# Rotary partner products moved from VectorE to a ScalarE copy and a GpSimd multiply

## The edit

For units 1 to 7 (v > 0) the odd products are no longer VectorE's. ACT copies WK into t2 unmultiplied, after slot 3's exponentials and ahead of the high part of the chunk before; GpSimd multiplies t2 by the sine table in place and then adds it to t1. The copy waits until the sum before it has read t2. Unit 0 keeps the old form.

```diff
@@ gpsimd
             def rotary_sum(v, i):
                 pool.wait_ge(wk_free, 8 * v + 2 * i + 2)
+                if v > 0:
+                    pool.tensor_tensor(out=t2[:, :], in0=t2[:, :], in1=sin[:, CH * (i % 2):CH * (i % 2) + CH],
+                                       op=ALU.mult).then_inc(sin_ok, 1)
+                    pool.wait_ge(sin_ok, 4 * (v - 1) + i + 1)
                 pool.tensor_tensor(out=t1[:, i % 3, :], in0=t1[:, i % 3, :], in1=t2[:, :],
                                    op=ALU.add).then_inc(s_ready, 1)
@@ scalar
+            def partner_copy(v, i):
+
+                act.wait_ge(wk_full, 8 * v + 2 * i + 2)
+                act.wait_ge(s_ready, 4 * v + i)
+                act.activation(t2[:, :], WK[:, :], ACT.Copy).then_inc(wk_free, 1)
...
+                        if k == 3 and s < 4 and not last:
+                            partner_copy(u + 1, s)
                         i = {(1, 3): 0, (2, 3): 1, (3, 3): 2, (4, 2): 3}.get((s, k))
                         if i is not None and not last:
                             high(u + 1, i)
@@ vector
                         q = PRODUCTS.get((s, k))
-                        if q is not None and not last:
+                        if q is not None and not last and q % 2 == 0:
                             rotate(u + 1, q, WK)
```

More of the change, by code:

```diff
@@ L272, in block_kernel @@
         s_ready = sem("s_ready")
+        sin_ok = sem("sin_ok")
         h_ready = sem("h_ready")
```

## What the kernel has to compute

```python
def _apply_rope(x, cos, sin):
    x1, x2 = halves of x
    rot = jnp.concatenate([-x2, x1], axis=-1)
    return x * cos + rot * sin
...
k_rope = _apply_rope(heads(x @ W_krope, 32), cos, sin)
q_rope = _apply_rope(heads(q_c @ W_qrope, 32), cos, sin)
scores = causal(q @ k.T * scale)          # 8 content features and 32 rotary ones
out = softmax(scores) @ v
x = x + out @ W_o
x = x + experts(layernorm(x))
```

## Baseline

| | before |
|---|---|
| time, median of 3 | 582.84 us |
| the profiled execution, its span | 590.04 us, 588.3 us |
| granted TensorE clock, mean | 0.917 |
| PE busy | 511.8 us (87%) |
| VectorE (DVE) busy | 380.2 us (65%) |
| ACT busy | 305.1 us (52%) |
| GpSimd (POOL) busy | 251.1 us (43%) |
| chain that ended last | PE 65%, DVE 14%, DMA 8%, issue 6%, ACT 3% |

### Profiler output for the unedited kernel

One profiled execution on the slowest core, in us unless ns is written; L12 is line 12 of the kernel. 1 busy time (PEld: TensorE's weight loads), 2 busy tenths in 40 slices (PEclk: granted clock), 3 DMA queues, 4 the chain that ended last, 5 costly groups with the idle time before them and its releaser, 6 DMA issues.

```text
span 588.3 us, 10184 instructions
## 1 busy us (share of the span) xinstructions
PE 511.8 (87%) x2770; PEld 315.3 (54%) x2770; DVE 380.2 (65%) x1106; ACT 305.1 (52%) x755; POOL 251.1 (43%) x426
## 2 busy tenths in 40 slices
PE   2999688999999998999798699989986869999990
PEld 1555344445545445545345353543433758999990
DVE  7351578688788687788377559977812445555663
ACT  2723146637747547548335553674752434666650
POOL 7342046355354353363163125377310025777451
PEclk9975589999999999999799899999977779999995
DMA  5059926807717527337506420657412001243123
GB/s 168 18 137 293 313 45 141 207 14 180 186 36 181 149 63 177 83 79 168 122 11 161 108 56 19 143 140 289 102 52 72 0 15 37 67 145 120 34 73 116
DMA packets 43447, 66.47 MB, mean 113 GB/s; under 512 B 14912, under 2 KB 27456, under 8 KB 43168
## 3 DMA queue, kind: packets, MB, share of 16 engines
q1 hardware_dynamic: 40384, 60.54, 39.9%
q0 software_dynamic: 2496, 5.13, 2.6%
q10 hardware_dynamic: 512, 0.13, 0.1%
HBM read 26.05 MB, written 16.95 MB: 73 GB/s over the span
## 4 chain that ended last, share of the span: by engine, by line
PE 65%; DVE 14%; DMA 8%; issue 6%; ACT 3%; SPq 3%; POOL 0%; ACTq 0%; DVEq 0%; POOLq 0%
PE bank L1408 13%; PE bank L1443 11%; PE bank L1429 9%; PE bank L1648 5%; PE bank L1336 5%; DVE m L1012 4%; DVE bank L1017 3%; DMA stack<-mrow 3%; PE bank L1640 3%; PE bank L1340 2%; ACT probs L787 2%; PE bank L1627 1%; DMA stack<-content 1%; PE bank L1452 1%; PE bank L1629 1%
## 5 line engine op out<-in xcount | busy, mean ns | idle before, releaser
L787 ACT ACTIVATE probs<-bank 128x512 f32<-128x512 f32 (+3 forms) x384 | 171.4, 492 | 142.9 <-PE bank L1429 140.6
L1408 PE MATMUL bank<-stack 120*128 120x512 f32 (+2 forms) x384 | 152.4, 406 | 18.2 <-DVE m L1017 8.0
L1429 PE MATMUL bank<-stack 121*128 121x512 f32 (+2 forms) x384 | 151.8, 423 | 6.3 <-DMA stack<-mrow 3.3
L676 POOL TENSOR_SCALAR_AFFINE_SELECT probs<-probs 128x128 f32<-128x128 f32 x256 | 72.3, 294 | 139.6 <-ACT probs L787 137.1
L1408 PEld LDWEIGHTS bank<-stack 120*128 120x128 f32 x384 | 74.9, 196 | 100.4 <-DVE m L1017 40.0
L1012 DVE TENSOR_REDUCE m<-bank 128x1 f32<-128x512 f32 x128 | 88.1, 688 | 19.8 <-PE bank L1408 19.1
L1429 PEld LDWEIGHTS bank<-stack 121*128 121x128 f32 x384 | 71.4, 193 | 52.1 <-ACT probs L787 30.8
L1017 DVE CUSTOM_DVE_ANT_0 bank<-bank,mask 128x128 f32<-128x128 f32 (+3 forms) x128 | 62.4, 506 | 35.1 <-PE bank L1408 34.3
L1443 PE MATMUL bank<-probs,vals 128*9 128x512 f32 (+3 forms) x768 | 82.0, 505 | 0.1
L1017 DVE CUSTOM_DVE_ANT_0 bank<-bank,mask,m 128x128 f32<-128x128 f32 (+3 forms) x128 | 71.0, 555 | 14.9 <-PE bank L1408 6.5
L1257 DVE TENSOR_TENSOR hid<-bank,sg 128x352 f32<-128x352 f32 x46 | 24.1, 524 | 35.0 <-ACT sg L904 27.8
(11 more groups left out here) (170 smaller groups left out, 736.6 us busy)
## 6 DMA issues: line engine op xcount, KB each, us to landing
stack<-rot_kh SPq DMA_DIRECT2D x64, 128.0 KB, 2.4
stack<-rot_qh SPq DMA_DIRECT2D x64, 128.0 KB, 2.4
stack<-content SPq DMA_DIRECT2D x16, 384.0 KB
stack<-rot_kl SPq DMA_DIRECT2D x32, 128.0 KB, 2.4
content<-probs SPq DMA_DIRECT2D x8, 512.0 KB, 5.4
stack<-rot_ql SPq DMA_DIRECT2D x32, 128.0 KB, 2.5
gu_in<-gate_up SPq DMA_DIRECT2D x8, 352.0 KB, 5.4
slot_x<-empty SPq DMA_DIRECT2D x4, 516.0 KB, 4.2
```

What stands on the lines that cost most here:

```text
L676: pool.affine_select(out=tri_p, in_=tri_p, compare_op=ALU.is_ge, fill=0.0, base=0, pattern=[[1, P]], channel_multiplier=-1).then_inc(maske ...
L787: act.activation(probs[c][:, j, p_off(c, kt):p_off(c, kt) + width], ST[(before(c, j) + kt) % len(ST)][:, at:at + width], ACT.Exp, scale=SC ...
L1408: pe.matmul(MX[n % len(MX)][:, 0:width], qs[p][0:QK, j, q0:q0 + P], ks[p][0:QK, j, k0:k0 + width], start=True, stop=True).then_inc(mx_done, 1)
L1429: pe.matmul(ST[n % len(ST)][:, 0:width], ks[p][0:QK + 1, j, P * kt:P * kt + P], qs[p][0:QK + 1, j, q0:q0 + width], start=True, stop=True). ...
```

## On the chip

The kernel now needs 2.3% more time.

The kernel takes 598.68 us (median of 4 runs, 595.06 to 601.31) against 584.21 us of the kernel before in the same comparison: 1.0229 times as long, 95% interval 1.0178 to 1.028, so 2.3% slower, or 13.4 us of the 584.21 us. The profiled execution after took 601.31 us, its span is 599.5 us, 11.2 us more than in that profile and 20.9 us more than in a second one taken later (578.6 us).

The account below looks back on a forecast made before the run. PE was taken to bound the changed stretch, VectorE close behind; 7 to 8 us of late scores over six of seven units, less 4 us of VectorE relief, gave 586.5 us, with 580 to 593 us 8 times in 10.

Parts of the forecast that it names:

- The wait of ACT: Last high part, item 4: the late sum holds ACT some 2.3 us; score banks hide about half, score about 1.2 us late.
- VectorE's relief: 28 sine multiplies, 19 us, leave VectorE; little on the path, about 4 us credited, mostly in the unit with routing work.
- The other way that the prediction named: Sine multiplies oftener on the path, ACT's wait in the banks' slack: half of 19 us back, 574 us; over 1% faster 0.13.
- The sum over the units: Score about 1.2 us late in six of the seven units, 7 to 8 us, less the 4 us credit: 586.5 us.
- The durations: Added work per piece: ACT's copy about 0.60 us, GpSimd's multiply about 1.28 us, 28 of each.

## Review

### Why the prediction was right about the wait and wrong about the size

**The main cause.** The partner product's way grew from one VectorE multiply and one GpSimd sum to ACT copy, GpSimd multiply, GpSimd sum, with a high and a low part of the chunk before queued in between. The kernel lost 2.3% (1.0229, interval 1.0178 to 1.028), and about half of it or more is the order: with ACT's high part taken ahead of the copy, all work kept, the ratio was 1.0071; with GpSimd's last sum taken ahead of the low part before it, 1.011; with both, 1.0087. The rest comes with GpSimd's multiplies: with ACT's high part first and the multiplies left out, ACT's copies kept, the ratio was 0.9966 (0.9919 to 1.0013). ACT's 28 copies of 0.597 us cost nothing that these runs show.

**The wait of ACT: right.** The prediction had the last chunk's sum end so late that ACT stands some 2.3 us in front of the last high part in item 4 (the fifth of a unit's eight) and a score starts 1.2 us late. Measured: 1.90 us in unit 3, and item 4 of units 1 to 4 longer by 1.11 to 1.13 us. In both changed orders item 4 went back to 5.14 us.

**VectorE's relief: about right as a size.** The prediction credited 4 us for 28 sine multiplies. With the multiply cut to 8 columns, and nothing given to ACT and GpSimd, the kernel gained 0.54%, 3.2 us. So this credit is not what made the sum too low. The other way that the prediction named, half of 19 us won back, was put at 574 us (582.84 less 9.5 is 573.3) and did not come.

**The sum over the units: wrong.** This is the step that failed. The prediction counted a score 1.2 us late in six of the seven units, 7 to 8 us, took the 4 us off and ended the bill there, at 586.5 us, where the time is 598.68 us. ACT did stand 1.3 to 1.9 us in all seven units, but item 4 grew by the 1.1 us in four of them only, 4.5 us together; in unit 5 it kept its 8.84 us. And two terms were put at nothing, without a reason, both of GpSimd's added time: what comes later behind item 4, and what VectorE's routing loses beside GpSimd.

The first is the lateness behind item 4. The last low part ended 6.6 us after item 4's start instead of 4.4 us, and the copies into the next unit's operand stack wait for it. The next unit's first row maximum comes 9.6 us after item 4's start in most units before. In unit 1 the third load landed at 8.56 us before and at 11.63 us after, PE waited for it, and items 5 to 7 took 2.3 us more. Of the five profiles with the low part at 5.3 us (either or both orders changed, or the copy on VectorE) four still show unit 1 longer by 2.1 to 2.6 us; in the four with it at 4.4 us (two of the kernel before, the shorter sine multiply, and no multiply on GpSimd) the first row maximum had no such wait in unit 1. The landing itself varies: issued at 6.6 us, the third load landed at 9.16 us in one profile and at 10.67 us in another. The kernel before had about a microsecond in hand for that in unit 1, and the change spent it. In unit 3 the kernel before stood in the same place for 1.42 and 0.81 us, its third load landing at 11.11 and 10.50 us, so this wait is not the change's alone.

The second is unit 6, whose VectorE also does the routing, and where the prediction looked for most of its 4 us. Unit 6 took 52.3 us after, and 54.5 and 55.6 us in the two profiles of the kernel in which VectorE copied and GpSimd multiplied, against 49.9 and 49.7 us before. The 32 VectorE instructions of the routing took 9.1 us in both profiles before, 11.0 us after, 11.5 us in those two profiles, and 9.2 us without the multiplies. One that reads two SBUF operands and meets GpSimd's elementwise work can last about as long as that: 1.31 us instead of 0.22 us. Two of the 32 did so before as well (1.16 and 1.02 us). Where PE comes to need what is behind them it stands: 1.67 us in item 4 of unit 6 after, 0.76 us before. It need not: with ACT's high part first, with GpSimd's order kept or changed, the 32 took 9.95 and 10.95 us, PE stood 0.79 and 0.77 us in that place, and unit 6 took 49.0 and 49.3 us, no more than before. With GpSimd's last sum alone moved up, the 32 took 10.1 us and unit 6 52.6 us. In item 4 after, in items 2 and 4 where VectorE copied, and in item 2 of that last kernel, the granted clock also fell to half (1.2 of 2.4 GHz) for 3.4 us, but nowhere in unit 6 before or with ACT's high part first; whether the wait sets that off is not shown. The Trainium skill's page "SBUF — State Buffer", section "Who interferes with whom", says that a VectorE instruction with two SBUF inputs contends with a GpSimd instruction that reads SBUF. The trace agrees: the 0.22 us instruction reads two SBUF operands and grew sixfold, while the row maximum, whose other operand is a PSUM bank, kept its mean (555 ns before, 557 ns after).

**The durations: right.** GpSimd's multiply took 1.283 us for VectorE's 0.69 us, and ACT's copy 0.597 us. The Trainium skill's page "GPSIMD Engine Reference", section "Engine selection", puts two-input elementwise work at about twice VectorE's time on GpSimd; the trace agrees with 1.86 times, VectorE's multiply reading one operand from PSUM.

**What stays open.** In the traces item 4, the loads of unit 1 and unit 6 make 9.3 us, beside 13.4 us in the timed runs. A rival for part of the rest is the granted clock in unit 0: the profile after has 13.7 us at half clock there, from 85.8 us on, and items 2 and 3 took 6.33 and 7.22 us instead of 5.35 and 5.12, 3.1 us more. Five of the ten profiles have it: four of the six with GpSimd's multiplies, and of the four without them the one with nothing but a shorter sine multiply, but neither of the kernel before. No run shows what sets it off. In the kernels with ACT's high part first the loss of 0.7 to 0.9% is more than the 2.1 to 2.6 us of unit 1, and unit 6 has no part in it. How much each of the two missing terms has was not separated by a timed run, and the multiplies were not left out in the changed kernel's own order.

### What to carry to other kernels

Before work is moved to an idler engine, follow one piece of it through every queue that it now passes, in the order in which that queue is written, down to the last consumer (here the next unit's loads), and compare the arrival with the time in hand there; busy shares say nothing of it. When one engine hands to another and takes back, put first in each queue what the other waits for: exchanging two steps in ACT's queue took back 1.6 of the 2.3%. And look for the stage in which the relieved engine does other work on SBUF operands: GpSimd's time can come back there as VectorE's, as in unit 6 after (9.1 us of routing became 11.0).

### What was not expected of the hardware

VectorE's small routing instructions lasted up to 1.31 us instead of 0.22 us beside GpSimd's 1.28 us elementwise work, and a copy of 64x128 took 1.19 us beside the new multiply instead of 0.35 us beside a select. The copy in the profile after:

```profile
375.53 1.27 POOL L592 TENSOR_TENSOR t<-t,sin 128x512 f32<-128x512 f32 x1
375.69 1.19 DVE L1162 COPY totb<-tot 64x128 f32<-64x128 f32 x1
```

And in the second profile of the kernel before:

```profile
360.02 0.29 POOL L676 TENSOR_SCALAR_AFFINE_SELECT probs<-probs 128x128 f32<-128x128 f32 x1 [0.60 <-ACT probs L787]
360.04 0.35 DVE L1149 COPY totb<-tot 64x128 f32<-64x128 f32 x1
```

Two profiles of one and the same kernel also differ by more than expected: spans of 588.3 and 578.6 us, at mean granted clocks of 0.917 and 0.928.
